# Local layers: one chain of inverse roots on GpSimd for three batches, and a new order on every engine

## The edit

It touches the local layers alone.

- The inverse roots of q's and k's norms (64 columns), of the mid layer norm (4) and of the output layer norm (4) become one chain of 14 links over 72 columns on GpSimd, for three batches at once. The third Newton step and the second become one polynomial step. VectorE's chain, its copy of q's norms and the four `scale_max` go; one small product of VectorE (`negmean`) comes.
- `to_unit` multiplies q and k (1024 columns, not k's 512) by their norms; the exponent needs no scale any more. `turn_q` now waits for it as `turn_k` does.
- The base of the residual goes into `work` rather than a buffer of its own.
- The order on every engine, the plan of the banks and the depth of the pipeline are new. SyncE still issues `shift_mid` and then `mix_v`.

```diff
+        def deviations(n, l):          # GpSimd
+            ...
+            base = LINKS * n
+            x, y = squared_all[:, lo:hi], rnorm[:, lo:hi]
+            s, t = rtmp[:, 0, lo:hi], rtmp[:, 1, lo:hi]
...
+            for turn in range(2):
+                nc.gpsimd.tensor_tensor(s, y, y, ALU.mult).then_inc(chain, 1)
...
         def to_unit(n, t):
             pool.wait_ge(rope_added, 4 * n + t + 1)
-            u = rot[:, t, INNER:2 * INNER].rearrange("p (h d) -> p h d", d=DH)
-            nc.gpsimd.tensor_tensor(u, u, rnorm[:, t, LHEADS:2 * LHEADS].unsqueeze(2).to_broadcast([P, LHEADS, DH]), ALU.mult)\
+            each = 2 * LHEADS
+            u = rot[:, t, :].rearrange("p (h d) -> p h d", d=DH)
+            nc.gpsimd.tensor_tensor(u, u, rnorm[:, t * each:(t + 1) * each].unsqueeze(2).to_broadcast([P, each, DH]), ALU.mult)\
                 .then_inc(unit, 1)
...
 # SyncE
-            store_out(at(s, 4), layer_at(s, 4, l))
-            load_resid(at(s, 2), layer_at(s, 2, l))
-            shift_mid(at(s, 2))
-            mix_v(at(s, 1))
+            load_resid(at(s, 4), layer_at(s, 4, l))
+            store_out(at(s, 7), layer_at(s, 7, l))
+            shift_mid(at(s, 3))
+            mix_v(at(s, 2))
```

More of the change, by code:

```diff
@@ L633, in wait_apart @@
     engine.sem_inc(passed, 1)
[L636 to L665, removed]
 NEWTON = 3
-FAST_LINKS = 1 + 3 * NEWTON
 RSQRT_LINKS = 1 + 4 * NEWTON
@@ L708, in wait_freed, with run_local @@
             return
-def run_local(engine, step, depth, end=LSTEPS):
-    for s in range(depth + 1):
+def run_local(engine, step, depth, end=LSTEPS, more=0):
+    first = depth + 1 + more
+    for s in range(first):
         step(s, 0)
-    with engine.Fori(depth + 1, NB) as s:
+    with engine.Fori(first, NB) as s:
         step(s, 0)
-    for s in range(NB, NB + depth + 1):
+    for s in range(NB, NB + first):
         step(s, 1)
-    with engine.Fori(NB + depth + 1, LSTEPS) as s:
+    with engine.Fori(NB + first, LSTEPS) as s:
         step(s, 1)
@@ L735, in sem @@
         return ctx.enter_context(nc.semaphore(name))
+    NORMS = 2 * LHEADS * TILES
+    ALL_NORMS = NORMS + 2 * TILES
+    LINKS = 14
     wqkv_in = sb("wqkv_in", [P, 3 * INNER])
@@ L754, in local_layers @@
     squares = sb("squares", [P, 2, 2 * INNER])
[L755 to L758, removed]
+    sumsq = sb("sumsq", [P, NORMS])
+    squared_all = sb("squared_all", [P, ALL_NORMS])
+    rnorm = sb("rnorm", [P, ALL_NORMS])
+    rtmp = sb("rtmp", [P, 2, ALL_NORMS])
     rot = sb("rot", [P, TILES, 2 * INNER])
@@ L801, in local_layers @@
     summed, rope_added, unit = sem("summed"), sem("rope_added"), sem("unit")
-    chain_qk, q_norm_ready = sem("chain_qk"), sem("q_norm_ready")
+    chain = sem("chain2")
     v_ready, v_taken, v_mixed = sem("v_ready"), sem("v_taken"), sem("v_mixed")
@@ L818, in local_layers @@
     y_ready, x_written = sem("y2_ready"), sem("x_written")
-    out_stats, out_moments, out_done, stored = sem("out_stats"), sem("out_moments"), sem("out_done"), sem("stored")
+    out_stats, out_aggr, out_moments, out_done, stored = sem("out_stats"), sem("out_aggr"), sem("out_moments"), sem("out_done"), sem("stored")
     passed_sp, passed_dve, passed_pool = sem("passed_sp2"), sem("passed_dve2"), sem("passed_pool2")
[L822 to L828, removed]
+    X_AT, OUT_AT, H3_AT, DOWN_AT = 0, 2, 1, 3
+    QK_AT = ((0, 0, 3, 1), (1, 1, 2, 3))
+    TQ_AT, TK_AT, V_AT = (2, 2, 2, 2), (3, 3, 3, 3), (2, 0, 2, 3)
+    S_AT, PT_AT, W_AT = (4, 6, 4, 6), ((0, 1, 0, 0), (3, 2, 3, 1)), (0, 1, 2, 1)
+    GATE_AT, VALUE_AT = (2, 2, 3), (3, 2, 0)
     DOWN_W = 16 * (11 * LAYERS + 1)
@@ L932, in _ @@
         load_small()
-        for s in range(1, 5):
+        for s in range(1, 8):
             step(s, 0)
         load_attention(1)
-        with sp.Fori(5, NB) as s:
+        with sp.Fori(8, NB) as s:
             step(s, 0)
         load_feed(1)
-        for s in range(NB, NB + 5):
+        for s in range(NB, NB + 8):
             step(s, 1)
-        with sp.Fori(NB + 5, LSTEPS) as s:
+        with sp.Fori(NB + 8, LSTEPS) as s:
             step(s, 1)
-        for s in range(LSTEPS, LSTEPS + 4):
+        for s in range(LSTEPS, LSTEPS + 7):
             step(s, 1)
@@ L982, in turn_q @@
             wait_freed(pe, users)
-            pe.wait_ge(rope_added, 4 * n + t + 1)
+            pe.wait_ge(unit, 4 * n + t + 1)
             for j in range(LPAIRS):
@@ L1093, in step @@
         def step(s, l):
+            turn_half(at(s, 2), 2, 0, ((at(s, 2), z_taken, 4, 1),))
+            up_value(at(s, 4), 0, ((at(s, 2), ptB_taken, 4, 3), (at(s, 5), x_written, 1, NB + 1),))
+            turn_half(at(s, 2), 3, 1, ((at(s, 2), z_taken, 4, 2),))
+            turn_half(at(s, 2), 3, 0, ((at(s, 2), ptA_taken, 4, 3),))
+            weigh_v(at(s, 2), 2, ((at(s, 4), gelu_done, 3, 2), (at(s, 2), ptB_taken, 4, 2),))
             weigh_v(at(s, 2), 3, ((at(s, 2), ptB_taken, 4, 4),))
-            project_v(at(s, 1), 0, ((at(s, 2), ptA_taken, 4, 4), (at(s, 1), rope_done[1], 4, 3),))
@@ L1113, in step @@
[L1113 to L1116, removed]
+            project_v(at(s, 1), 3, ((at(s, 4), gelu_done, 3, 3), (at(s, 2), ptB_taken, 4, 3), (at(s, 1), rope_done[1], 4, 4),))
+            up_value(at(s, 4), 1, ((at(s, 1), v_taken, 4, 3), (at(s, 2), z_taken, 4, 3), (at(s, 4), gelu_done, 3, 2),))
@@ new lines, in step @@
+            turn_normed(at(s, 3), ((at(s, 2), z_taken, 4, 4), (at(s, 4), h3_taken, 1, 1),))
+            turn_k(at(s, 1), 0, ((at(s, 1), v_taken, 4, 4),))
+            turn_q(at(s, 1), 0, ((at(s, 4), gated_done, 3, 2), (at(s, 1), v_taken, 4, 3),))
+            project_qk(at(s, 0), 0, 1, ((at(s, 3), h3_taken, 1, 1), (at(s, 2), z_taken, 4, 4), (at(s, 1), rope_done[0], 4, 4),))
+            turn_k(at(s, 1), 1, ((at(s, 1), ck_taken, 4, 1),))
+            turn_q(at(s, 1), 1, ((at(s, 1), cq_taken, 4, 1),))
@@ new lines, in step @@
+            project_qk(at(s, 0), 0, 0, ((at(s, 0), hT_low, 1, 1),))
+            turn_k(at(s, 1), 2, ((at(s, 1), ck_taken, 4, 2),))
+            turn_q(at(s, 1), 2, ((at(s, 1), cq_taken, 4, 2),))
+            project_qk(at(s, 0), 1, 1, ((at(s, 0), rope_done[1], 4, 1),))
+            turn_k(at(s, 1), 3, ((at(s, 1), ck_taken, 4, 3),))
+            turn_q(at(s, 1), 3, ((at(s, 1), cq_taken, 4, 3),))
+            project_qk(at(s, 0), 1, 0, ((at(s, 0), rope_done[0], 4, 1),))
+            project_qk(at(s, 0), 2, 0, ((at(s, 1), ck_taken, 4, 4),))
@@ L1119, in step @@
+            project_out(at(s, 2), layer_at(s, 2, l), 0, ((at(s, 0), rope_done[1], 4, 3), (at(s, 1), cq_taken, 4, 4), (at(s, 4), gated_done, 3, 2),))
             project_out(at(s, 2), layer_at(s, 2, l), 1, ())
-            project_qk(at(s, 0), 2, 1, ((at(s, 0), rope_done[1], 4, 2),))
+            project_qk(at(s, 0), 3, 1, ((at(s, 0), rope_done[0], 4, 3),))
             project_out(at(s, 2), layer_at(s, 2, l), 2, ())
-            project_qk(at(s, 0), 3, 1, ((at(s, 3), gelu_done, 3, 3), (at(s, 1), ck_taken, 4, 3), (at(s, 0), hT_low, 1, 1),))
+            scores(at(s, 1), 2, ((at(s, 1), exp_done, 4, 1),))
@@ L1123, in step @@
             project_out(at(s, 2), layer_at(s, 2, l), 3, ())
[L1124 to L1128, removed]
@@ L1136, in step @@
[L1136 to L1139, removed]
-            turn_half(at(s, 1), 2, 1, ((at(s, 0), cq_taken, 4, 1), (at(s, 2), mid_done, 1, 1),))
-            turn_half(at(s, 1), 2, 0, ((at(s, 3), x_written, 1, NB + 1), (at(s, 0), rope_done[0], 4, 3),))
-            turn_half(at(s, 1), 3, 0, ((at(s, 1), z_taken, 4, 2),))
@@ L1143, in step @@
-            turn_q(at(s, 0), 1, ((at(s, 1), z_taken, 4, 1), (at(s, 0), rope_done[1], 4, 4),))
-            turn_half(at(s, 1), 3, 1, ((at(s, 1), ptB_taken, 4, 3),))
-            weigh_v(at(s, 1), 2, ((at(s, 1), ptA_taken, 4, 3),))
-        run_local(pe, step, 3)
+            turn_half(at(s, 1), 0, 1, ((at(s, 0), rope_done[1], 4, 4), (at(s, 1), ck_taken, 4, 4),))
+            turn_half(at(s, 1), 0, 0, ((at(s, 4), gated_done, 3, 3), (at(s, 0), rope_done[0], 4, 2),))
+            scores(at(s, 1), 3, ((at(s, 1), exp_done, 4, 2),))
@@ new lines, in step @@
+            down(at(s, 4), layer_at(s, 4, l), 0, ((at(s, 1), ptB_taken, 4, 1), (at(s, 4), gelu_done, 3, 3),))
+            turn_half(at(s, 1), 1, 0, ((at(s, 0), rope_done[0], 4, 4), (at(s, 3), h3_taken, 1, 1),))
+            turn_half(at(s, 1), 1, 1, ((at(s, 2), mid_done, 1, 1), (at(s, 0), rope_done[1], 4, 3),))
+            down(at(s, 4), layer_at(s, 4, l), 1, ())
+            down(at(s, 4), layer_at(s, 4, l), 2, ())
+            up_gate(at(s, 3), 0, ((at(s, 1), ptB_taken, 4, 2), (at(s, 2), mid_done, 1, 1), (at(s, 4), gated_done, 3, 2),))
@@ L1149, in _ @@
+            down(at(s, 4), layer_at(s, 4, l), 3, ())
+            weigh_v(at(s, 1), 0, ((at(s, 1), ptA_taken, 4, 1),))
+            weigh_v(at(s, 1), 1, ((at(s, 1), ptA_taken, 4, 2),))
+            turn_half(at(s, 1), 2, 1, ((at(s, 4), x_written, 1, NB + 1), (at(s, 1), ptB_taken, 4, 1),))
```

(224 more changed lines are left out.)

97 lines of the change are left out of this document (16 added, 81 removed).

## The computation

```python
for l in range(2):
    h = shift_token(x)                       # second half of the features comes from the token before
    q, k, v = split(h @ wqkv[l])             # 8 heads of 64
    q, k = rotary_xpos(l2norm(q) * qs, l2norm(k) * ks)
    x = x + local_attention(q, k, v) @ wo[l] # window of 64: own window and the one before
    h = shift_token(x)
    h = (h - mean) / sqrt(var + 1e-5) * ln_g + ln_b
    a, g = split(h @ w1[l] + b1[l])
    x = x + (a * gelu(g)) @ w2[l] + b2[l]
x = layernorm(x0 + x)
```

## Baseline

| | |
|---|---|
| time, median of 3 | 3520.82 us (3519.63 to 3521.83) |
| profiled execution | 3517.41 us, span 3515.6 us |
| busy over the span | PE 89%, DVE 74%, ACT 67%, GpSimd 47% |
| chain that ended last, its largest lines | SPq L841 6%, DMA v_mix<-v 5%, PE L1039 3%, ACT L1213 3% |
| 2500 to 2900 us, busy | PE 338.56, DVE 333.41, ACT 288.68, GpSimd 218.99 us |

### Its profile

The page is one execution under the profiler, slowest core; times in us unless marked ns, Lnnn a source line. Parts: engine busy times, 40 slices in busy tenths (PEclk is TensorE's granted clock), DMA queues, the critical chain, the costliest instruction groups (busy, mean ns, idle before and its releaser), DMA issues. The chain is left out here.

```text
span 3515.6 us, 77939 instructions
## 1 busy us (share of the span) xinstructions
PE 3131.3 (89%) x25728; PEld 2208.3 (63%) x25728; DVE 2616.9 (74%) x4896; ACT 2358.1 (67%) x6102; POOL 1661.9 (47%) x2200
## 2 busy tenths in 40 slices
PE   7999999999999999999994788888888888888885
PEld 4666656666666666666662567666667666667664
DVE  5777777777777777777774688888888888888873
ACT  5666666666666666666662676777777777777773
POOL 2344434444444344444443655555555555555551
PEclk9999999999999999999996899999999999999997
DMA  3000000000000000000001111111111111111111
GB/s 86 1 10 10 4 8 10 10 9 3 11 10 10 2 10 11 10 1 7 7 7 47 32 31 31 31 33 33 33 32 25 38 43 42 45 43 32 42 42 29
DMA packets 118965, 81.30 MB, mean 23 GB/s; under 512 B 79346, under 2 KB 108060, under 8 KB 116636
## 3 DMA queue, kind: packets, MB, share of 16 engines
q1 hardware_dynamic: 118684, 77.80, 9.2%
HBM read 19.08 MB, written 8.39 MB: 8 GB/s over the span
## 5 line engine op out<-in xcount | busy, mean ns | idle before, releaser
L538 POOL TENSOR_SCALAR probs<-probs,rec 128x512 f32<-128x512 f32 x1024 | 695.3, 692 | 969.9 <-DVE rec L370 952.7
L491 ACT ACTIVATE probs<-bank,negmax 128x512 f32<-128x512 f32 x1024 | 693.2, 684 | 318.5 <-DVE negmax L365 296.5
L365 DVE TENSOR_REDUCE negmax<-bank 128x2 f32<-128x1024 f32 x512 | 623.2, 1217 | 370.4 <-PE bank L246 370.4
L255 PEld LDWEIGHTS bank<-ident,probs 128*128 128x128 f32 x4096 | 452.0, 141 | 224.5 <-issue 165.5
L255 PE MATMUL bank<-ident,probs 128*128 128x128 f32 x4096 | 573.3, 278 | 10.6 <-issue 8.6
L1571 POOL TENSOR_TENSOR rot<-rot,rot_sin 128x1024 f32<-128x1024 f32 x128 | 304.3, 2378 | 435.3 <-DVE rot_sin L1359 435.2
L273 PE MATMUL bank<-probsT,v 128*64 128x512 f32 x2048 | 496.8, 606 | 0.9 <-DVE x_sum L395 0.9
L1213 ACT ACTIVATE probs<-bank,negmax,q_norm 128x128 f32<-128x128 f32 x1024 | 454.5, 476 | 63.6 <-DVE negmax L1401 56.8
L246 PE MATMUL bank<-kT,qT 64*128 64x512 f32 x3072 | 464.4, 419 | 1.8 <-DVE kT L360 1.4
L485 ACT ACTIVATE probsT<-bank 128x512 f32<-128x512 f32 x512 | 305.7, 597 | 224.9 <-PE bank L255 224.8
L246 PEld LDWEIGHTS bank<-kT,qT 64*128 64x128 f32 x3072 | 266.9, 185 | 228.7 <-issue 117.8
(11 more groups left out here) (114 smaller groups left out, 5637.8 us busy)
## 6 DMA issues: line engine op xcount, KB each, us to landing
v_mix<-v SPq DMA_DIRECT2D x32, 512.0 KB, 4.6
v_mix<-v SPq DMA_DIRECT2D x32, 384.0 KB, 5.9
x_slot<-in_L_attn_x SPq DMA_DIRECT2D x16, 256.0 KB, 3.0
work<-in_L_attn_x SPq DMA_DIRECT2D x8, 512.0 KB, 7.4
work<-x_sum SPq DMA_DIRECT2D x16, 256.0 KB, 2.3
resid<-x_base SPq DMA_DIRECT2D x16, 256.0 KB, 2.1
x_slot<-work SPq DMA_DIRECT2D x32, 128.0 KB
h_in<-x_mid SPq DMA_DIRECT2D x32, 128.0 KB
```

What stands on the lines that cost most here:

```text
L255: last = nc.tensor.transpose(bank[:, 4 + h, k * P:(k + 1) * P], probs[:, t, h, k * P:(k + 1) * P], ident[:, :])
L365: nc.vector.tensor_reduce(negmax[:, t, :], bank[:, 2 * (t % 2):2 * (t % 2) + 2, :], AX_X, ALU.max, negate=True).then_inc(max_ready, 1)
L491: last = nc.scalar.activation(probs[:, t, h, :], bank[:, 2 * (t % 2) + h, :], ACT.Exp, bias=negmax[:, t, h:h + 1], accum_out=sums[:, t, h: ...
L538: nc.gpsimd.tensor_scalar(probs[:, t, h, :], probs[:, t, h, :], rec[:, t, h:h + 1], 1.0, ALU.mult, ALU.mult).then_inc(normed, 1)
```

## Forecast, written ahead of the run

A loop over add_mid, shift, copy of v, weigh_v and scores was taken to set the pace: 47.0 + 5.4 - 1.4 = 51.0 us a turn, 31 x 4.0 = 124 us more, 3645, trimmed for overlap to 3635 us (3540 to 3710).

## On the chip

Slower: a run takes 2.9% more time than it did.

The kernel after took 3622.98 us (median of 4, 3622.35 to 3629.14) against 3521.32 us before in the same runs: a ratio of 1.029 (95% interval 1.0273 to 1.0308), 102 us slower. The forecast was 3635 us, within 3540 to 3710.

What follows compares the result with a forecast made beforehand.

Steps and rivals of the forecast that it cites:

- Transfers unchanged at 15.0 us: From add_mid over SyncE's shift of x_mid and copy into v_mix to weigh_v: stays 15.0 us a turn.
- Seven more projections between weigh_v and the first scores: TensorE there has fourteen projections for seven, 0.78 us each: 5.4 us more, less 1.4 us of wait, 4.0 net.
- From the first scores to add_mid about 14 us: First scores to add_mid's end: VectorE's second reciprocal waits for the second exponent, so about 14 us as before.
- The removed chain worth 1.4 us a turn: Taking the inverse-root chain off VectorE saves only TensorE's wait for the normed tile, about 1.4 us a turn.
- The rival: Transfers add_mid to v_mix far under 15 us; TensorE's 40.0 us plus 2.5 set the turn: 3380 us; chance of faster 0.22.
- the sentence that GpSimd has room for the wider `to_unit` products: On GpSimd, busy 26.5 of 47.0 us before: it gets wider to_unit products and has room for them.

## Looking back

### Why the prediction came out right, and what it did not see

**The main cause.** The local layers advance by a loop, not by any one engine's load: SyncE shifts x_mid after `add_mid` and only then copies v for the first `weigh_v`. In the kernel after, TensorE waits 9.4 us a turn for that copy (75.6 us in eight turns) where it waited 4.4 us before, and the turn is 50.3 us instead of 47.0. The new order of TensorE took work out of the stretch in which the copy was awaited and put it into the stretch behind `weigh_v`, where it lengthens the loop. Moving 1.1 us of work from there to ahead of `weigh_v` took 26 us off (3597 us). That the rest of the moved work counts in the same way is reasoned from the trace and was not tried. From the first add_mid to the last the kernel after takes 90 us more (31 distances of 50.4 us where they were 47.5); some 5 us more lie before the first and 9 us behind the last. In the profiled executions that makes 104 us, and the medians differ by 102.

**Transfers unchanged at 15.0 us: right.** From the end of add_mid to weigh_v it is 14.7 us after (2722.06 to 2736.77).

**Seven more projections between weigh_v and the first scores, less the wait for the normed tile, 4.0 us: right in size, a little low, but only in part the path.** The stretch went from 18.1 to 22.8 us, so 4.7 us more, and TensorE is busy in nearly all of it. But the chain that ended last goes through TensorE only for the first 16.5 us, with nine of the fourteen projections. Then it goes over to VectorE, which works from its copy of k to the end of the next add_mid, 19.1 us, without a gap. The parts of the loop are thus 14.7 us of transfers, 16.5 us of TensorE and 19.1 us of VectorE, with TensorE nearly as busy in the last as VectorE. The forecast counted all seven added projections at their full time up to the first scores; for the five that stand in VectorE's part that is not shown, and that the sum came out so close is in part luck.

**From the first scores to add_mid about 14 us, as before, since VectorE has to wait for the second exponent: high by 1.2 us, and for another reason.** It is 12.8 us, and VectorE waits for nothing in it. In the kernel before, the chain ran through ScalarE's exponentials there, and in 400 us VectorE waited 5.0 us for them; in 400 us of the kernel after, such a wait does not occur. What sets the 12.8 us is the order of VectorE's own work. The errors together leave 50.3 us where 51.0 was forecast. The time, 3623 us for 3635, is near also because the forecast left out two things that nearly cancel: the last turns are short, so that 31 distances add up to 90 us and not to the 102 us that 31 times 3.3 us would give, and some 14 us come in ahead of the first add_mid and behind the last.

**The removed chain worth 1.4 us a turn, the length of TensorE's wait for the normed tile: the size is right.** In the kernel before, a chain of six links fewer on VectorE gave 46 us in time, 1.2 to 1.5 us a turn, and that wait was gone. As VectorE's busy time fell by 1.3 us a turn as well, this alone does not rule out that its load sets the turn. Two other results speak against it: with the copy of v first the kernel got 79 us faster with the same busy time of VectorE, and the change took 4 us a turn off VectorE, and the kernel got slower.

**The rival, that with the wait for the copy gone TensorE's work sets the turn and the time is 3380 us: this step fails for the kernel after.** Its condition, transfers much shorter than 15 us, did not come about (14.7 us), and removing the wait did not bring the time. The rival took the copy as the only thing awaited, and so did the first theory tested. With the copy of v issued ahead of the shift the wait was gone and the kernel still took 3615 us. The step behind it was the sentence that GpSimd has room for the wider `to_unit` products. By busy time it has (29.6 us of 50.3). But GpSimd now makes the roots of the mid norm and goes on to four `to_unit` of 1.9 us each at once, and `norm_mid` on VectorE, which waits for the same roots, runs beside them: four products of 128x128 took 7.41 us against 1.1 us before. In the kernel after as it stands they take 3.7 us, and TensorE does not wait for them. Thus shift, moments, GpSimd's chain, `norm_mid` and `turn_normed` form a second path: once the copy is out of the way, it lets the turns be only 0.3 us shorter in the mean (50.1 for 50.4 us). Holding `to_unit` until `norm_mid` was done brought the four products back to 1.12 us. Alone that gave nothing (3628 us), as the copy was still awaited; together with the copy first it gave 3434 us, 189 us under the kernel after and still 54 us above the rival's figure.

That VectorE is the one that waits agrees with the Trainium skill, "SBUF — State Buffer", section "Who interferes with whom": `tensor_scalar` can enter a mode that takes the port pair which VectorE shares with GpSimd, and whichever instruction comes second is blocked for the whole of the other. By that rule four products are stretched to the length of four `to_unit`, and the trace agrees: 7.41 us beside 7.48 us.

**What this says of the change itself.** With the copy first in both kernels and `to_unit` held in the one after, 3434 us stand against 3442 us: the change as a whole, chains and orders together, is then worth 8 us. From add_mid to add_mid it is worth more, 44.2 for 44.9 us, 21 us in all; of this 9 us are lost again behind the last add_mid and 2.5 us before the first. Without the hold the change costs 173 us. The wait at the copy hid both; it was in the kernel before as well, where moving the copy alone gives 79 us. The comparison is not quite even: in the kernel before with the copy first `norm_mid` grew from 1.1 to 4.0 us beside GpSimd, and a hold was not tried there.

**Left open.** Which part of the new order is needed by the one chain on GpSimd, and which could have been left as it was, was not tried. Nor was any run made that moves the added projections one by one, so their share in the 102 us is known only for 1.1 us of work. With the copy first and `to_unit` held, a turn of 43.5 us still has up to 5.4 us in which TensorE is idle; its largest wait is for VectorE's copy of the probabilities, which stands behind the moments and so behind the shift.

### What to carry to other kernels

Add up the loop from one turn to the next before looking at loads: an engine's wait that is ended by a transfer is paid for by everything between that wait and what starts the transfer, so work moved from in front of the wait to behind it can cost nearly its full time, as far as the chain goes through that engine (here 1.1 us moved the other way gave 0.9 us a turn). When a wait is taken away and the time stays, look for a second path of the same length; only an experiment that opens both shows what either is worth. After a chain has moved to GpSimd, look at what VectorE does in the same microseconds, since the consumer of its result may start exactly with GpSimd's next long operation.

### What the runs showed of the hardware

- A VectorE `tensor_scalar` of 128x128 in fp32 from SBUF takes 0.28 us alone (four in 1.12 us). Beside back-to-back GpSimd products of 128x1024 (1.9 us each) four took 7.41 us: each one 1.84 to 1.94 us, the length of one GpSimd product. GpSimd did not get slower (four in 7.48 us). In the kernel before with the copy first, `norm_mid` also grew, to 4.0 us, beside four GpSimd products of 128x512 that took 4.04 us.
- After an idle stretch of 9.4 us TensorE's granted clock was 0.56 over the next 3.43 us, and two `weigh_v` took 3.43 us where the next two took 2.02 us at 1.00. Such a wait thus costs about 1.4 us behind its own length. Before, a wait of 4.3 us was followed by the same: 3.53 us for the pair, at a granted clock of 0.53. The Trainium skill, "TensorE: Matmul & The Clock Gate", section "What's actually happening", describes the two levels, 1.2 and 2.4 GHz, with idleness leading to the lower one; the trace agrees.
- In the kernel after SyncE spent 6.56 us on the third transfer of the shift, which moves 3 x 64 values of one partition, and 0.7 us on each of the two large ones. What stood behind it on the queue, the copy of v, was issued only then: the third began at 2723.69 and the copy at 2730.38.
